# Node tables of all three attention rounds written in one opening phase of a four-layer graph kernel

**Profile.** The page is one execution under the profiler, slowest core; times in us unless marked ns, Lnnn a source line. Parts: engine busy times, 40 slices in busy tenths (PEclk is TensorE's granted clock), DMA queues, the critical chain, the costliest instruction groups (busy, mean ns, idle before and its releaser), DMA issues. The chain is left out here.

```text
span 5592.3 us, 71142 instructions
## 1 busy us (share of the span) xinstructions
PE 3995.4 (71%) x13492; PEld 2096.8 (37%) x13492; DVE 4663.2 (83%) x15292; ACT 3714.5 (66%) x7167; POOL 3555.7 (64%) x3214
## 2 busy tenths in 40 slices
PE   5106888886888888688888800576777588878887
PEld 5102333332333333233333300344444355545554
DVE  6887999996999999699999856788988699977665
ACT  0566888886888888588888800566766488872222
POOL 0006777775677777577777500577777676767776
PEclk6558999998999999899999955677877799998887
DMA  3781111111111111111111189544444466652221
GB/s 109 239 301 44 37 40 42 41 43 32 32 39 41 41 43 42 29 34 40 39 43 43 32 295 350 198 155 160 162 163 160 141 196 202 202 167 65 63 68 52
DMA packets 259273, 589.93 MB, mean 105 GB/s; under 512 B 71647, under 2 KB 77247, under 8 KB 257701
## 3 DMA queue, kind: packets, MB, share of 16 engines
q1 hardware_dynamic: 156580, 402.19, 21.0%
q0 software_dynamic: 102400, 185.16, 12.1%
HBM read 314.04 MB, written 297.80 MB: 109 GB/s over the span
## 5 line engine op out<-in xcount | busy, mean ns | idle before, releaser
L818 PE MATMUL rounds_ps_hid<-rounds_n,all_w 128*128 128x512 f32 x1200 | 629.8, 608 | 0.0
L513 POOL DMA_INDIRECT h_tables<-rounds_new,rounds_end_high x400 | 430.0, 1075 | 269.2 <-DVE rounds_new L632 152.2
L828 PE MATMUL rounds_ps_y<-rounds_hid,all_w 128*128 128x512 f32 x1200 | 564.8, 593 | 0.0
L503 POOL DMA_INDIRECT rounds_hs<-h_tables,all_src_idx x400 | 473.0, 1182 | 123.5 <-issue 123.2
L503 POOL DMA_INDIRECT rounds_hd<-h_tables,all_dst_idx x400 | 450.1, 1125 | 122.0 <-issue 122.0
L728 ACT ACTIVATE rounds_hid<-rounds_ps_hid,all_b 128x512 f32<-128x512 f32 x600 | 412.3, 688 | 155.7 <-PE rounds_ps_hid L818 153.6
L962 POOL DMA_INDIRECT gat_gs<-x_table,all_src_idx x200 | 230.8, 1154 | 369.8 <-POOLq L849 305.7
L755 PE MATMUL rounds_ps_x<-all_ident,rounds_xs 128*128 128x128 f32 x600 | 95.2, 283 | 405.0 <-DVE rounds_xs L538 405.0
L818 PEld LDWEIGHTS rounds_ps_hid<-rounds_n,all_w 128*128 128x128 f32 x1200 | 233.9, 196 | 296.9 <-issue 258.6
L828 PEld LDWEIGHTS rounds_ps_y<-rounds_hid,all_w 128*128 128x128 f32 x1200 | 228.3, 190 | 287.6 <-issue 285.6
L1212 PE MATMUL gat_ps_t<-all_ident,gat_xn 128*128 128x128 f32 x392 | 76.2, 360 | 324.3 <-ACT gat_xn L135 324.3
(11 more groups left out here) (300 smaller groups left out, 13213.9 us busy)
## 6 DMA issues: line engine op xcount, KB each, us to landing
h_tables<-start_y SPq DMA_DIRECT2D x196, 256.0 KB, 2.4
layer_xe<-edges SPq DMA_DIRECT2D x100, 256.0 KB, 4.0
start_x_ring<-in_x SPq DMA_DIRECT2D x98, 256.0 KB, 2.8
close_x<-in_x SPq DMA_DIRECT2D x49, 512.0 KB, 5.5
close_h<-h_tables SPq DMA_DIRECT2D x49, 512.0 KB, 5.9
x_table<-close_a SPq DMA_DIRECT2D x49, 512.0 KB, 3.0
x_table<-close_b SPq DMA_DIRECT2D x49, 512.0 KB, 4.4
gat_x<-x_table SPq DMA_DIRECT2D x49, 512.0 KB, 5.0
```

What stands on the lines that cost most here:

```text
L503: pool.indirect_dma_start(out=tile(rows, j), out_offset=None, in_=tables[:, :], in_offset=AX(ap=tile(idx, c * TILES + j, 1), axis=0)).then ...
L513: pool.indirect_dma_start(out=tables[:, :], out_offset=AX(ap=tile(end, c * TILES + j, 1), axis=0), in_=tile(new[k], j), in_offset=None, bo ...
L818: pe.matmul(ps_hid[j % 2][:, :], tile(w["w1"], j), n3[m % 2][:, :], start=True, stop=True)\
L828: last = pe.matmul(t["ps_y"][:, :], tile(w["w2"], j), tile(hid[m % 2], j, CHUNK), start=j == 0, stop=j == HC - 1)
```

**Timings so far.**

| what | value |
| --- | --- |
| median of three runs | 5602.51 us (5602.22 to 5602.9) |
| profiled execution, its own time | 5594.13 us |
| its span | 5592.3 us, 71142 instructions |
| busy | PE 71%, DVE 83%, ACT 66%, POOL 64% of the span |
| DMA | 589.93 MB, mean 105 GB/s |
| marks in the setup | from about 60 to 158 us |
| `start_tables` | about 160 to 428 us |
| three rounds, 150 chunks | about 430 to 3222 us |
| `close_rounds` | about 3222 to 3525 us |
| layers 1 to 3 | from 3525 us to the end |

**Computes.**

```python
for _ in range(3):
    x = _ln(h, norm_w, norm_b)
    x = _graph_attention(x, src, dst, nin_w, nin_b, Wqkv)   # softmax over each run of equal dst
    y = _ln(x, no_w, no_b)
    y = gelu(y @ W1 + b1) @ W2 + b2
    h = y + h
# outside: h = relu(layernorm(x)); x = x + (result of the rounds)
```

**Patch.** The marks and degrees move from the setup into `start_tables`, now one chunk of 512 edges per slot beside one unit of 1024 nodes. That phase writes for every node `h`, `h + c`, `h + 2c` into three separate tables, `x + 3c + h` into the table of layer 1 and that plus the bias into another, and gathers `x` at every edge's destination into `edges_x`. Round r gathers from table r and scatters into table r + 1; the last scatters `new + x` straight into layer 1's table, with `x` loaded from `edges_x`. The running constant and `close_rounds` are gone. The order and lags of the rounds' stages differ on all engines, and some semaphores are merged.

```diff
-            run_slots(v, steps, 2, [(0, marks), (1, degrees)])          # setup
-        close_rounds(nc, w, inp, tables, x1_tab, x2_tab)
 # start_tables, sync
+            def store_rounds(c, m):
+                k = m % 2
+                sp.wait_ge(t["rounds_ready"], c + 1)
+                sp.dma_start(unit(tabs[1], c), a_rows[k][:, :]).then_inc(out_done[k], DMA)
+                sp.dma_start(unit(tabs[2], c), b_rows[k][:, :]).then_inc(out_done[k], DMA)
...
+            run_slots(sp, EDGE_CHUNKS, EDGE_CHUNKS, [
+                (1, load_dst), (4, store_h, UNITS), (3, store_gx), (4, store_rounds, UNITS), (0, load_x, UNITS),
+                (4, store_x2, UNITS), (4, store_x1, UNITS)], turns)
 # start_tables, gpsimd
+                for j in tiles:
+                    pool.indirect_dma_start(
+                        out=tile(gx[m % 3], j), out_offset=None, in_=inp["x"][:, :],
+                        in_offset=AX(ap=tile(w["dst_idx"], c * TILES + j, 1), axis=0)).then_inc(gathered[k], DMA)
...
+                for half in halves:
+                    last = pool.tensor_tensor(tile(q_rows[k], half, CHUNK), tile(p_rows[k], half, CHUNK),
+                                              w["l1_b4"][:, :], ALU.add)
+            run_slots(pool, EDGE_CHUNKS, EDGE_CHUNKS, [
+                (0, gather_x), (2, x2_rows, UNITS)], turns)
 # start_tables, vector
+                for half in halves:
+                    v.tensor_tensor(tile(a_rows[k], half, CHUNK), tile(h[k], half, CHUNK), w["c4"][:, :], ALU.add)
+                for half in halves:
+                    last = v.tensor_tensor(tile(b_rows[k], half, CHUNK), tile(h[k], half, CHUNK), w["c8"][:, :], ALU.add)
...
+                    v.tensor_tensor(tile(x[m % 4], half, CHUNK), tile(x[m % 4], half, CHUNK), w["c12"][:, :], ALU.add)
...
+            run_slots(v, EDGE_CHUNKS, first, [
+                (0, spread, UNITS), (1, next_rounds, UNITS), (1, add_constant, UNITS), (None, v.drain),
+                (0, moments, UNITS), (2, degrees), (1, x1_rows, UNITS), (0, same_run), (None, v.drain),
+                (0, shifts, UNITS), (0, marks)], turns)
 # attention_rounds, vector
-                def add_lc(c, m):
-                    v.tensor_tensor(hs[m % 3][:, :], hs[m % 3][:, :], w["lc4"][:, :], ALU.add)
-                    v.tensor_tensor(hd[m][:, :], hd[m][:, :], w["lc4"][:, :], ALU.add)
+                def add_x(c, m):                                        # last round alone
+                    v.tensor_tensor(xe[m % 3][:, :], xe[m % 3][:, :], hd[m][:, :], ALU.add)
...
-                run_slots(v, EDGE_CHUNKS, first, [
-                    (1, add_bias), (None, v.drain), (1, spread_2), (1, scale_s), (None, v.drain), (1, moments_2),
-                    (3, norm_3), (0, add_lc), (2, weigh_v), (2, sum_e), (None, v.drain), (0, spread_1),
-                    (None, v.drain), (0, moments_1), (2, sum_ve), (1, normed_s), (None, v.drain), (2, softmax_out),
-                    (4, new_rows), (0, weigh), (1, products), (None, v.drain), (1, max_before), (None, v.drain),
-                    (1, above_max), (None, v.drain), (1, arguments)], turns)
+                (1, spread_2), (None, v.drain), (1, moments_2), (2, arguments), (0, spread_1), (2, weigh_v),
+                (None, v.drain), (3, norm_3), (2, sum_e), (2, sum_ve), (0, moments_1), (None, v.drain),
+                (1, normed_s), (2, softmax_out), (0, scale_s), (0, weigh), (1, products), (None, v.drain),
+                (1, max_before), (4, new_rows), (0, add_bias), (None, v.drain), (1, above_max)]
 # attention_rounds, gpsimd
-                run_slots(pool, EDGE_CHUNKS, EDGE_CHUNKS, [(0, gather), (5, scatter)], turns)
+                (6, scatter), (0, gather)], turns)
```

More of the change, by code:

```diff
@@ L34 @@
 QK_SCALE = float(D) ** -0.5
-RING = 8
 DMA = 16
@@ L217, in _ @@
                 sp.dma_start(to, frm).then_inc(t["loaded"], DMA)
[L218 to L227, removed]
         @block.gpsimd
@@ L292, in _ @@
                 v.tensor_copy(tile(w["l1_b4"], j), t["ps_b"][:, 0:D])
-            v.memset(count[1][:, MARKS - 1:MARKS], 0.0)
             v.drain()
[L296 to L313, removed]
-            run_slots(v, steps, 2, [(0, marks), (1, degrees)])
-            v.drain()
-            v.reciprocal(w["rdeg"][:, :], w["deg"][:, :])
+            v.tensor_scalar(w["c8"][:, :], w["c4"][:, :], 2.0, None, ALU.mult)
+            v.tensor_scalar(w["c12"][:, :], w["c4"][:, :], 3.0, None, ALU.mult)
         @block.scalar
@@ L352, in _ @@
               .then_inc(t["pe_out"], 1)
[L354 to L361, removed]
 def nodes(tab, c, at=0):
@@ L371, in unit, with start_tables @@
     return tab[bass.ds(c * UNIT + at, UNIT), :].rearrange("(p j) d -> p (j d)", p=P)
-def start_tables(nc, w, inp, tables):
+def start_tables(nc, w, inp, tabs, x1_tab, x2_tab, edges_x):
     with ExitStack() as ctx:
         t = {"phase": "start"}
[L378 to L388, removed]
+        alloc(nc, ctx, t, "x0 x1 x2 x3 h0 h1 a0 a1 b0 b1 p0 p1 q0 q1", [P, UNIT])
+        alloc(nc, ctx, t, "gx0 gx1 gx2 same ones count0 count1", [P, CHUNK])
+        alloc(nc, ctx, t, "dst0 dst1 dst2", [P, 1 + CHUNK], I32)
+        alloc(nc, ctx, t, "st", [P, 12 * TILES])
+        alloc(nc, ctx, t, "mom0 mom1", [P, 4 * TILES])
+        alloc(nc, ctx, t, "lv rs0 rs1 sh0 sh1", [P, 2 * TILES])
+        alloc(nc, ctx, t, "ps_cnt0 ps_cnt1", [P, CHUNK], F32, "psum")
+        semaphores(nc, ctx, t,
+                   "x_in0 x_in1 dst_in0 dst_in1 stats rstd shift h_ready rounds_ready x1_ready x2_ready counted "
+                   "columns gathered0 gathered1 out0 out1 gx_out0 gx_out1")
+        many = lambda name, n=2: tuple(t[f"{name}{i}"] for i in range(n))
+        x, gx, dst = many("x", 4), many("gx", 3), many("dst", 3)
+        h, a_rows, b_rows, p_rows, q_rows, count, mom, rs, sh, ps_cnt = (
+            many(n) for n in "h a b p q count mom rs sh ps_cnt".split())
+        x_in, dst_in, gathered, out_done, gx_out = (many(n) for n in "x_in dst_in gathered out gx_out".split())
+        first, turns = 4, 12
+        tiles, halves = range(TILES), range(2)
+        rows = range(2 * TILES)
         block = ctx.enter_context(nc.Block())
@@ L392, in _ @@
         def _(sp):
[L393 to L405, removed]
@@ L407, in _, with load_x @@
-            run_slots(sp, NODE_CHUNKS, first, [(4, store), (0, earlier_load), (4, store_again), (0, load)])
-            for k in range(2):
-                sp.wait_ge(s_out[k], 2 * DMA * (NODE_CHUNKS // 2))
+            def load_x(c, m):
+                k = m % 2
+                if c >= 2:
+                    sp.wait_ge(x_in[k], (c - k) * (DMA // 2))
+                if c >= 4:
+                    sp.wait_ge(t["x1_ready"], c - 3)
+                sp.dma_start(x[m % 4][:, :], unit(inp["x"], c)).then_inc(x_in[k], DMA)
@@ new lines, in load_dst, with store_h @@
+            def load_dst(c, m):
+                k = m % 2
+                if c >= 2:
+                    sp.wait_ge(dst_in[k], (c - k) * (DMA // 2))
+                if c >= 3:
+                    sp.wait_ge(t["counted"], c - 2)
+                sp.dma_start(dst[m % 3][:, :], inp["dst_ext"][bass.ds(c * CHUNK, 1 + CHUNK)].partition_broadcast(P))\
+                  .then_inc(dst_in[k], DMA)
+            def store_h(c, m):
+                k = m % 2
+                sp.wait_ge(t["h_ready"], c + 1)
+                sp.dma_start(unit(tabs[0], c), h[k][:, :]).then_inc(out_done[k], DMA)
@@ new lines, in store_rounds, with store_x1 @@
+            def store_rounds(c, m):
+                k = m % 2
+                sp.wait_ge(t["rounds_ready"], c + 1)
+                sp.dma_start(unit(tabs[1], c), a_rows[k][:, :]).then_inc(out_done[k], DMA)
+                sp.dma_start(unit(tabs[2], c), b_rows[k][:, :]).then_inc(out_done[k], DMA)
+            def store_x1(c, m):
+                k = m % 2
+                sp.wait_ge(t["x1_ready"], c + 1)
+                sp.dma_start(unit(x1_tab, c), p_rows[k][:, :]).then_inc(out_done[k], DMA)
@@ new lines, in store_x2, with store_gx @@
+            def store_x2(c, m):
+                k = m % 2
+                sp.wait_ge(t["x2_ready"], c + 1)
+                sp.dma_start(unit(x2_tab, c), q_rows[k][:, :]).then_inc(out_done[k], DMA)
+            def store_gx(c, m):
+                k = m % 2
+                sp.wait_ge(gathered[k], (c - k) * (DMA * TILES // 2) + TILES * DMA)
+                if c >= 2:
+                    sp.wait_ge(gx_out[k], (c - k) * (DMA // 2))
+                sp.dma_start(nodes(edges_x, c), gx[m % 3][:, :]).then_inc(gx_out[k], DMA)
@@ new lines, in _, with gather_x, x2_rows @@
+            run_slots(sp, EDGE_CHUNKS, EDGE_CHUNKS, [
+                (1, load_dst), (4, store_h, UNITS), (3, store_gx), (4, store_rounds, UNITS), (0, load_x, UNITS),
+                (4, store_x2, UNITS), (4, store_x1, UNITS)], turns)
+            for k in range(2):
+                sp.wait_ge(out_done[k], 5 * DMA * len(range(k, UNITS, 2)))
```

(187 more changed lines are left out.)

129 lines of the change are left out of this document (54 added, 75 removed).

**Estimate beforehand.** The prediction took VectorE and DMA, seldom overlapping fully, to bound the new opening phase and GpSimd's indirect DMAs the rounds: 5602 - 18 - 60 = about 5524 us, given as 5520 us, range 5435 to 5600 us.

**After the run.** The edit saved 4.0% of the run time.

The kernel after takes 5383.11 us (5368.24 to 5388.41, four runs) against 5602.7 us: a ratio of 0.9603, with a 95% interval of 0.9583 to 0.9622. The profiled execution took 5368.24 us, its span is 5366.4 us; it was the fastest of the four, so the spans of the two traces differ by 225.9 us and the medians by 219.6.

What follows compares the result with a forecast made beforehand.

Steps and rivals of the forecast that it cites:

- 18 us outside the rounds: Setup marks, opening and closing phases, some 670 us, replaced by one opening phase of 655 us; net gain 15 to 20 us.
- 60 us in the rounds: Rounds: dropping two passes over the running constant was to save 0.4 us per chunk over 150 chunks.
- The step that failed: Rounds: GpSimd's twelve indirect DMAs need 17.2 us per chunk, mean 17.65, so only 0.4 of VectorE's 1.37 us is saved.
- the bytes (560 us): New opening phase: 154 MB of large transfers and about 39 MB gathered, 193 MB, at 346 GB/s.
- 13 us per unit of 1024 nodes: New opening phase: VectorE and DMA seldom overlap fully, so 13 us for each of 49 units, 655 us with filling.
- The rate of 346 GB/s: DMA rate of the old closing phase, used to price the new opening phase's 193 MB at 560 us.
- VectorE's sum: New opening phase, per unit: eight passes, eight statistics, eight aggregations and marks, 11 us, 12 with drains, so 600 us.
- The way to the other side: Opening phase waits for stores at 16 us per unit, 800 us; rounds gain nothing: about 5720 us; slower 0.12.

**Why the prediction failed.**

It gave 5520 us and a range of 5435 to 5600 us; the kernel takes 5383 us. The direction held, and both terms were too small: 18 us outside the rounds, where 103 us came, and 60 us in the rounds, where 120 us came.

**The rounds: GpSimd was taken for a second full engine.** A chunk is 512 edges; the rounds work 150 of them. The step that failed read a chunk of 17.2 us in which GpSimd waited for nothing as its floor, and so let only 0.4 us of VectorE's saving through. VectorE stood for only 0.18 us in the same 17.2, and it was the one that set the time. (The 0.4 us by which the mean chunk was longer are the chunks in which the loop turns, every sixth, and the change did not remove those.) With the two passes alone taken out of the kernel before, the same twelve indirect DMAs fitted into chunks of 16.5 us, and the kernel took 5505.8 us instead of 5602.7; the 97 us all came from the rounds. GpSimd's busy time is not its own: the chunk of 17.18 us held 13.52 us of it, a chunk after the change, 15.88 us long, holds 12.53. The windows view of the kernel before and then of the kernel after, one chunk each:

```profile
1169.73:1186.91 17.18, 15.13 (x44) 6.68 (x43) 16.43 (x48) 15.42 (x28) 13.52 (x13) 1.00 0.15 44
```

```profile
1154.03:1169.91 15.88, 14.88 (x44) 6.74 (x43) 15.21 (x48) 15.06 (x28) 12.53 (x12) 1.00 0.14 38
```

A gather takes GpSimd at least 0.94 us, a scatter 0.98, with 0.30 us between two: 15.0 us for the twelve. Single ones take up to 2.0 us. Which instruction of another engine lengthens each wasn't tried.

**The rounds: the drains were not counted.** The prediction priced the passes and gave the new order of the stages nothing. The old order has eight drains on VectorE per chunk, the new one five. With the two passes put back into the kernel after, the usual chunk was 16.8 us against 17.2 before; with three drains more beside them it was 17.2 to 17.3. So three drains cost 0.4 us per chunk.

The two together explain the rounds: 17.2 us, less 1.2 for the passes, less 0.4 for the drains, is 15.6 us of VectorE. The traces agree: without its waits VectorE's work on a chunk takes 17.0 us before and 15.6 after. The chunk is 15.9 to 16.4 us in most cases, since VectorE now waits for others. Its longest waits over the rounds after the change:

```profile
engine line waited for: us in total, times, longest us
DVE rounds_st L100 <- DMA rounds_hd<-h_table,all_dst_idx: 112.2, 65, 20.0
DVE rounds_st L100 <- issue: 66.0, 24, 3.5
```

The gathered rows come last 65 times (six in the kernel before); six of these, 58 us together, are at the starts of the rounds, and only three of the others fall in the third round. The 24 waits that nothing is seen to end are all where the loop turns. In that round VectorE has one pass more, 16.1 us of work, and the chunk is 16.1 to 16.3 us all the same: there VectorE sets it again. GpSimd's limit was real, but it lay at least 1 us per chunk lower than the prediction put it. In the old order, with the two passes out, ScalarE and a short issue wait had already held 0.5 us of the 1.2 back.

**The opening phase: the overlap was better than assumed.** The prediction added VectorE's work (11 us, 12 with drains) and the bytes (560 us) and then set 13 us per unit of 1024 nodes, 655 us, because two engines this close would seldom overlap fully. They did: 11.4 us in the usual unit, 11.6 in the mean, and the phase took 578 us with VectorE busy 96% of the time and the DMA engines at a share of 0.94. VectorE set it: with two of the six large transfers left out it took 575 us, with four of VectorE's passes left out 499 us. GpSimd had as little idle time as VectorE, but it shortened its gathers as soon as VectorE had less to do. The rate of 346 GB/s, read from the closing phase as the ceiling, wasn't one either, since the same transfers ran at 397 GB/s once VectorE had less to do. Another 12 us of the 103 came from the marks: they had not begun at 60 us but at 47, where the setup ends in both kernels, and their last instruction is at 163; so some 115 us went with them, not 98.

**VectorE's sum was near for a wrong reason.** The prediction had 11 us per unit, 12 with drains. It priced each instruction at its length in the trace, but they overlap: a pass of 0.69 us starts 0.60 us after the one before it, eight statistics take 1.6 us and not 2.2, eight aggregations 0.64 and not 1.3, 2 us too much in all. And 1.8 us per unit that VectorE loses beside GpSimd's passes were not in the sum. No run prices the drains of this phase, the twelfth us. With GpSimd's two passes left out the scan fell from 2.28 to 1.28 us, the shift from 1.00 to 0.17, and the phase from 578 to 510 us. The two errors cancelled, which was luck. The Trainium skill, GPSIMD Engine Reference, section Key points, says that GpSimd shares its SBUF interfaces with VectorE and that VectorE's instructions with two SBUF inputs contend with it. The trace agrees: both of the lengthened instructions read two tiles of SBUF while GpSimd's `tensor_tensor` ran. A comparison that had begun 0.3 us before it kept its 0.69 us.

**What held.** Layers 1 to 3 did not change (2.7 us), nor did the filling and emptying between rounds (88 and 91 us before, 86 and 87 us after, from the last new rows of one round to the first of the next). The way to the other side, an opening phase that waits for its stores at 16 us per unit, did not come: VectorE waited 8 us in 400. The main cause of the outcome in the rounds is less work on VectorE, which set their time: 1.2 us of passes and 0.4 us of drains per chunk, of which 1.0 us came through. Outside the rounds it is that three phases, one of them nearly all VectorE's work and two with the DMA engines 90 and 96% busy, became one in which both work side by side: 195 MB before and 196 after, 735.6 us before and 632.4 after, setup included.

**What to carry to other kernels.**

When two engines seem full in the same chunk, ask which has instructions whose length can stretch. An engine whose single instructions vary between 0.95 and 1.9 us for the same work may only keep step with another; count its shortest instructions to find its floor, and take work from the other to test it. Price VectorE's instructions by the distance between starts, and count the drains of an order as well as its passes. VectorE's work and transfers can overlap almost wholly even at 95% of both: in the kernel before the opening and closing phases took 572 us without the marks, the merged phase takes 578 us with them.

**What the runs showed of the hardware.**

- Two passes of GpSimd (1.5 us each, 128x512, two SBUF inputs) lengthened two instructions of VectorE by 0.83 and 1.0 us. On GpSimd they cost the opening phase 68 us of 578. As an estimate, from the 0.60 us between the starts of two such passes, VectorE itself would have done them in 1.2 us per unit, less than the 1.8 it lost beside them; this was not tried.
- A drain on VectorE costs 0.13 us (0.4 us for three); between two scans it was 0.17 us.
- Where VectorE's loop turns, every sixth chunk, the chunk is longer by 2.3 to 6 us, and VectorE stands for 2.3 to 4.9 us of it with no releaser in the profile: chunks of 20.3 to 22.0 us among 17.2 in the kernel before. One round of one kernel (the passes put back, round 1) had none of it, though its second round had. Nothing here shows why.
- A gather of 128 rows on GpSimd takes 0.94 us at least; in the opening phase, beside VectorE's passes, single ones took 3.6 us.
- The DMA engines moved 340 GB/s at a share of 0.94, and 397 GB/s at 1.02, with the same transfers.
